# Three small transfers at the end of each attention block, moved from SyncE to GpSimd

## The chip, the cores and the metric

The kernel runs on all 8 cores of one Trainium2 chip. Each core runs the same program on its own share of the data and needs nothing from the others. Cores 0 to 3 are one die, cores 4 to 7 the other. A core has TensorE (PE), VectorE (DVE), ScalarE (ACT), GpSimd (POOL) and SyncE (SP), each with its own stream of instructions. An engine works through its stream strictly in order, and the engines meet at semaphores. Transfers between the chip's main memory and the cores' on-chip memory run on 16 DMA engines of a core; SyncE or GpSimd ask for them. In this kernel SyncE's transfers stand in the profile's queue q1 (hardware_dynamic), GpSimd's in q0 (software_dynamic).

The metric is the time in microseconds on the chip of the slowest of the 8 cores.

## The reference

One transformer layer on an input of 4 sequences of 4096 tokens and 1024 channels, with 16 heads of 64 channels and a feed-forward part of 4096 channels:

```python
def _L0_attn_ref(x, Wqkv, bqkv, Wo, bo, gamma, beta):
    qkv = (x @ Wqkv + bqkv).reshape(B, S, 3, H, D)
    ...
    q = _apply_rope(q, cos, sin)
    k = _apply_rope(k, cos, sin)
    scores = jnp.einsum('bhqd,bhkd->bhqk', q, k) / jnp.sqrt(jnp.float32(D))
    w = jax.nn.softmax(scores, axis=-1)
    attn = jnp.einsum('bhqk,bhkd->bhqd', w, v)
    ...
    h = x + attn @ Wo + bo
    return layernorm(h) * gamma + beta

def _L0_ffn_ref(x, w1, b1, w2, b2):
    h = jax.nn.gelu(jnp.einsum('bse,eh->bsh', x, w1) + b1, approximate=False)
    return jnp.einsum('bsh,he->bse', h, w2) + b2

x = x + _L0_attn_ref(_layernorm(x), Wqkv, bqkv, Wo, bo, gamma, beta)
x = x + _L0_ffn_ref(_layernorm(x), w1, b1, w2, b2)
```

## The kernel before, in words

**Share of a core.** Two cores share one sequence. A core makes the keys and values of all 4096 tokens (S), and the queries, the attention, the output projection and the feed-forward part of its own 2048 (OWN).

**Stages.** Before about 250 us the kernel normalizes the tokens and starts the projections. Then comes the long part: 32 attention blocks, each a pair of heads times a chunk of 512 queries, in the order of the list BLOCKS. A block has 32 steps (KC) of 128 keys. A step is two score matmuls on PE (line 1024), one exponential on ACT (line 1202) and, some steps later, the matmuls of the probabilities with the values (line 1051), which gather in one accumulator. A row of ones beside the values gives the sums of the softmax (the denominators) as row 64 of that accumulator. 1024 steps run one after the other. Between them stand pieces of other work: the remaining projections, the output projection and first half of the feed-forward part for tokens whose attention is finished (line 984). After the last step come the rest of these and the second half of the feed-forward part.

**What sets the order.** A function, schedule(), writes one list of events, SCHED, for all engines. Every engine walks this list from start to end and does what it has to do for a kind of event; what is not its own it passes over. So the order on an engine is that of the list, and an engine that waits at one event is late at all that follow. The kinds that matter here: "I", an item of a projection or of the feed-forward part on PE with its evacuation on VectorE; "K", squares of queries or keys on GpSimd (lines 671 to 677), and "D", their stores on SyncE; "C", a transfer on GpSimd that casts weights to bf16 (lines 575, 581, 589); "W2", the load of a cast weight on GpSimd (line 653); "X" and "XA", on GpSimd the load of a tile of x (line 598) and three elementwise operations on it (lines 609, 613, 614); "WL", a load of weights on SyncE (line 541), "FS" and "PL", the store and the load of partial sums of the feed-forward part on SyncE (lines 854 and 757).

**The end of a block** is the kind "B", with seven steps k that the list sets so many attention steps after the block's last one (END_LAGS, line 103: 6, 18, 19, 24, 31 and 33 for k = 1 to 6; 8, 11, 12, 15, 22 and 24 for the last block of a chunk of queries). In order:

- k=0, VectorE: copies the accumulator (line 1442); the accumulator is then free for the next block.
- k=1, SyncE: the transfer den<-pvcb, 4 KB, spreads the 1024 denominators from one partition over 128 partitions; it waits for the copy (semaphore pvf).
- k=2, VectorE: reciprocal (line 1447).
- k=3, SyncE: the transfer rec_s<-rec, 4 KB to main memory; it waits for the reciprocal (r8).
- k=4, SyncE: the transfer recb<-rec_s, 256 KB, reads the reciprocals back for 64 partitions; it waits for the landing of the one before (rd) and for the multiply of the block before (ao).
- k=5, VectorE: multiplies the accumulator's copy by the broadcast (line 1452, qao<-pvcb,recb).
- k=6, SyncE: stores the finished block (line 834).

VectorE also empties the accumulators of the items (line 1363 writes csn, line 1405 writes v_tm, line 1250 begins the rotation), in the order of the list, so an item's evacuation stands behind the multiply when the list has it so.

Of the kernel before, what the change touches and what calls it, by code (L numbers as in the profile page):

```python
# [321 lines left out]
def build_nc():  # L322
# [25 lines left out]
    rec_s = nc.dram_tensor("rec_s", [len(BLOCKS), 1024], F32, kind="Internal").ap()  # L348
# [9 lines left out]
    sb = Sems(nc, st)  # L358
# [40 lines left out]
    with (  # L399
# [42 lines left out]
        q_t, ao_t, pvc = qao[:, 0:1024], qao[0:64, 1024:2048], pvcb[0:65, :]  # L442
# [104 lines left out]
        def _(gpsimd):  # L547
# [45 lines left out]
            def load_x(u):  # L593
                b, k = turn(u)
                if 3 <= u < NTO - 1:
                    gpsimd.wait_ge(sb.h("l3"), u - 2)
                    gpsimd.wait_ge(sb.h("st%d" % b), 16 * (k - 1))
                gpsimd.dma_start(x_t[b], x_d[u * 128:(u + 1) * 128, :],
                                 ).then_inc(sb.h("x%d" % b), 16)
# [19 lines left out]
            for kind, i, k in SCHED:  # L619
# [5 lines left out]
                if kind == "W0":  # L625
                    gpsimd.wait_ge(sb.h("scr"), step)
                    if i == 0:
                        gpsimd.wait_ge(sb.h("item"), NBASE)
                        gpsimd.wait_ge(sb.h("evac"), NBASE)
                        gpsimd.wait_ge(sb.h("nsq"), len(ITS))  # L630
                        for par in range(2):
                            gpsimd.wait_ge(sb.h("kq%d" % par), 128 * len(ITS) // 2)
                        gpsimd.wait_ge(sb.h("pv"), PV_COUNT[8 * KC - 1])
                        gpsimd.wait_ge(sb.h("wc0"), 64)
                    if i < 4:
                        gpsimd.dma_start(
                            wo_t[:, i * 2048:(i + 1) * 2048],
                            wob_s[:, i * 2048:(i + 1) * 2048]).then_inc(sb.h("wol"), 16)
                    else:
                        src, dst = ((bo_d, bo_t), (gam_d, gam_t[:, :]), (bet_d, bet_t[:, :]))[i - 4]  # L640
                        gpsimd.dma_start(dst, src).then_inc(sb.h("vec"), 16)
                if kind == "X":
                    load_x(i)
                if kind == "XA":
# [83 lines left out]
        def _(sync):  # L728
# [44 lines left out]
            for kind, i, k in SCHED:  # L773
# [29 lines left out]
                if kind == "Q":  # L803
                    p, qi = BLOCKS[i]
# [7 lines left out]
                    ).then_inc(sb.h("qd%d" % (i % 2)), 16)  # L812


                if kind == "B" and k == 1:
                    sync.wait_ge(sb.h("pvf"), i + 1)
                    sync.dma_start(den8[:, :], pvc[64:65, :]).then_inc(sb.h("d8"), 16)
                if kind == "B" and k == 3:
                    sync.wait_ge(sb.h("r8"), i + 1)
                    sync.dma_start(  # L820
                        rec_s[i, :].rearrange("(p u) -> p u", u=8), rec8[:, :],
                    ).then_inc(sb.h("rd"), 16)
                if kind == "B" and k == 4:
                    sync.wait_ge(sb.h("rd"), 16 * (i + 1))
                    if i >= 1:
                        sync.wait_ge(sb.h("ao"), i)
                    sync.dma_start(
                        recb[0:64, :], rec_s[i, :].partition_broadcast(64),
                    ).then_inc(sb.h("rb"), 16)
                if kind == "B" and k == 6:  # L830
                    p, qi = BLOCKS[i]
                    sync.wait_ge(sb.h("ao"), i + 1)
# [404 lines left out]
        def _(vector):  # L1237
# [74 lines left out]
            for kind, i, k in SCHED:  # L1312
# [35 lines left out]
                if kind == "R" and k == 1:  # L1348
# [5 lines left out]
                        ALU.mult, ALU.mult).then_inc(sb.h("nb"), 1)  # L1354
                if kind == "I" and whole(i, k) and i >= NBASE:
                    what, _, arg = ITEMS[i]
                    vector.wait_ge(sb.h("item"), i + 1)
                    if what == "O":
# [211 lines left out]
```

## Time and profile before

| What | Value |
|---|---|
| Median of 3 runs | 1671.71 us (1667.86 to 1671.87) |
| The profiled execution's own time | 1677.59 us |
| Its span (core 5, the slowest) | 1676.1 us |
| Spans of the 8 cores | 1662.8 to 1676.1 us |
| Granted TensorE clock of the cores | 0.984 to 0.990 |
| Busy: PE | 1563.0 us, 93% |
| Busy: ACT | 1267.5 us, 76% |
| Busy: DVE | 652.9 us, 39% |
| Busy: POOL | 432.7 us, 26% |
| Queue q1 (asked for by SyncE) | 97472 packets, 168.70 MB |
| Queue q0 (asked for by GpSimd) | 42912 packets, 88.09 MB |

The profile is of one execution, on its slowest core. The span runs from the first to the last instruction; the execution's own time is 1.5 us longer. A busy time is summed over the whole span, so a low share of an engine says nothing of one place. In a timeline, a number in square brackets is the idle time of that engine just before the instruction, with the work that ended it. A landing is the time from the issue of a transfer to its completion.

### The profile page before, as it was taken

What the parts mean: (1) busy time and instruction counts of PE and PEld (TensorE: products, weight loads), DVE (VectorE), ACT (ScalarE), POOL (GpSimd) and SP (SyncE); (2) the same over time, 40 slices, a digit from 0 to 9 for tenths busy, and PEclk for the clock granted to TensorE, in tenths of its full rate; (3) what the DMA queues carried; (4) which work ended last, traced back from release to release, by engine and by line L of the source; (5) the groups of instructions that cost most, each with busy time, mean ns of one, the idle gap of its engine ahead of it and who ended that gap; (6) DMA issues with size and microseconds to landing.
All of it is one profiled execution on the core that took longest, in us unless ns stands there. A gap on an engine that the chain in (4) does not pass through costs nothing.

```text
span 1676.1 us, 35901 instructions; the slowest of 8 cores (1662.8 to 1676.1 us)
## 1 busy us (share of the span) xinstructions
PE 1563.0 (93%) x11876; PEld 785.3 (47%) x11876; DVE 652.9 (39%) x913; ACT 1267.5 (76%) x1288; POOL 432.7 (26%) x420
## 2 busy tenths in 40 slices
PE   3898999898999999788999999999999989999997
PEld 1443555454555554333445554555555434444443
DVE  3895577444443666100542354221632123410001
ACT  3464999798999999999999998999999933350210
POOL 0564243243311243003301421001424031032101
PEclk9999999999999999999999999999999999999999
DMA  9987665989822344324547764435566587593512
GB/s 225 285 227 195 179 155 146 150 125 134 141 89 80 118 132 122 86 58 87 132 97 185 182 154 132 139 122 174 151 198 220 182 263 244 170 301 124 164 38 76
DMA packets 140556, 259.10 MB, mean 155 GB/s; under 512 B 41824, under 2 KB 84960, under 8 KB 136288
## 3 DMA queue, kind: packets, MB, share of 16 engines
q1 hardware_dynamic: 97472, 168.70, 33.4%
q0 software_dynamic: 42912, 88.09, 24.1%
q8 instruction: 109, 1.79, 0.5%
q14 instruction: 63, 0.52, 0.1%
HBM read 214.52 MB, written 77.73 MB: 174 GB/s over the span
## 4 chain that ended last, share of the span: by engine, by line
PE 68%; ACT 11%; DMA 8%; issue 6%; DVE 6%; SPq 1%; ACTq 0%; DVEq 0%; POOL 0%; POOLq 0%
PE ps L1051 19%; PE ps L984 19%; PE ps L1077 12%; ACT ring L1202 10%; PE ps L1024 9%; PE ps L1121 3%; DMA wbuf<-wv 3%; PE ps L974 2%; DMA rec_s<-rec 1%; DMA recb<-rec_s 1%; DMA csn<-pre_s 1%; SPq L800 1%; DMA pre_s<-csn 1%; PE ps L1095 1%; PE ps L997 1%
## 5 line engine op out<-in xcount | busy, mean ns | idle before, releaser
L1202 ACT ACTIVATE ring<-ps,negB_t 128x1024 bf16<-128x1024 f32 x1024 | 1097.3, 1118 | 80.6 <-PE ps L1024 63.9
L1051 PE MATMUL ps<-ring,v_tm 64*65 64x512 bf16 x4096 | 623.6, 378 | 1.1 <-ACT ring L1202 0.5
L1024 PE MATMUL ps<-qao,k_fm 64*128 64x512 bf16 x2048 | 414.6, 379 | 36.6 <-ACT ring L1202 35.5
L1051 PEld LDWEIGHTS ps<-ring,v_tm 64*65 64x65 bf16 x4096 | 245.6, 107 | 220.9 <-issue 94.2
L1024 PEld LDWEIGHTS ps<-qao,k_fm 64*128 64x128 bf16 x2048 | 126.1, 94 | 167.0 <-issue 100.0
L984 PE MATMUL ps<-k_fm,wbuf 64*128 64x512 bf16 x1376 | 198.8, 379 | 3.3 <-DVE csn L1363 3.1
L1363 DVE COPY csn<-ps 128x1024 f32<-128x1024 f32 x48 | 58.8, 1225 | 244.4 <-PE ps L984 233.3
L671 POOL TENSOR_TENSOR sq_t<-stg 128x512 bf16<-128x512 bf16 x48 | 54.4, 1133 | 241.3 <-DVE stg L1265 238.8
L984 PEld LDWEIGHTS ps<-k_fm,wbuf 64*128 64x128 bf16 x1376 | 80.9, 94 | 71.6 <-issue 37.3
L1461 DVE TENSOR_TENSOR pvcb<-ps,pvcb 128x1024 f32<-128x1024 f32 x8 | 9.8, 1222 | 214.5 <-PE ps L1077 193.4
L1250 DVE TENSOR_SCALAR rope_t<-ps,bkq_s 128x512 f32<-128x512 f32 x36 | 27.2, 755 | 141.8 <-PE ps L984 141.7
L1442 DVE COPY pvcb<-ps 65x1024 f32<-65x1024 f32 x32 | 39.0, 1220 | 99.3 <-PE ps L1051 99.3
L984 PE MATMUL ps<-k_fm,lnT 64*128 64x512 bf16 x512 | 73.6, 376 | 0.0
L974 PE MATMUL ps<-wbuf,lnT 128*128 128x512 bf16 x256 | 60.6, 385 | 6.1 <-DMA wbuf<-wv 6.1
L589 POOL DMA_DIRECT2D w2b_s<-w x32 | 17.0, 530 | 190.7 <-PE ps L1024 190.7
L1452 DVE TENSOR_TENSOR qao<-pvcb,recb 64x1024 bf16<-64x1024 f32 x32 | 41.6, 1301 | 55.5 <-DMA recb<-rec_s 55.5
L984 PE MATMUL ps<-lnT,k_fm 64*128 64x512 bf16 x384 | 57.4, 391 | 5.3 <-DVE v_tm L1405 4.7
L1405 DVE TENSOR_TENSOR v_tm<-ps,bvb_s 128x512 bf16<-128x512 f32 x64 | 41.3, 688 | 53.1 <-PE ps L984 45.2
L677 POOL TENSOR_TENSOR sq_s<-sq_t 128x512 bf16<-128x512 bf16 x48 | 56.1, 1168 | 10.0 <-POOL sq_t L672 8.1
L1137 ACT COPY lnT<-ps 128x1024 bf16<-128x1024 bf16 x32 | 32.3, 1009 | 33.9 <-PE ps L920 33.5
L984 PE MATMUL ps<-lnT,wbuf 64*128 64x512 bf16 x384 | 55.0, 376 | 0.3 <-DVE negB_t L1433 0.3
L653 POOL DMA_DIRECT2D k_fm<-w2b_s x16 | 8.8, 549 | 162.4 <-PE ps L1024 162.0
(168 smaller groups left out, 1778.2 us busy)
## 6 DMA issues: line engine op xcount, KB each, us to landing
wbuf<-w1b_s SPq DMA_DIRECT2D x54, 512.0 KB, 4.4
pre_s<-csn SPq DMA_DIRECT2D x48, 512.0 KB, 5.2
lnT<-ln_s POOLq DMA_DIRECT2D x20, 1024.0 KB, 6.0
k_fm<-pre_s SPq DMA_DIRECT2D x27, 512.0 KB, 6.8
k_fm<-x SPq DMA_DIRECT2D x24, 512.0 KB, 12.3
csn<-pre_s SPq DMA_DIRECT2D x21, 512.0 KB, 8.2
csn<-csk SPq DMA_DIRECT2D x32, 256.0 KB, 3.0
csn<-snk SPq DMA_DIRECT2D x32, 256.0 KB, 4.1
```

The lines of the kernel that those rows point to most:

```text
L671: gpsimd.tensor_mul(sq_t[:, 0:512], e, e).then_inc(sb.h("sqa"), 1)
L677: gpsimd.tensor_add(sq_s[:, (it % 2) * 512:(it % 2) * 512 + 512], sq_t[:, 0:512], sq_t[:, 512:1024]).then_inc(sb.h("sqs"), 1)
L974: last = tensor.matmul(banks(i)[k], lhs, rhs, start=(dc == 0), stop=(dc == NDC - 1))
L984: last = tensor.matmul(banks(i)[y], lhs, rhs, start=(dc == 0 and k == 0), stop=(dc == NDC - 1 and k == 5), tile_position=(half.start, 0))
L1024: last = tensor.matmul(ps[:, b:b + 512], k_fm[half, p * S + kc * 128:p * S + kc * 128 + 128], q_t[half, (j % 2) * 512:(j % 2) * 512 + 512] ...
L1051: last = tensor.matmul(pv_b[hh][0:65, :], v_tm[half, v0:v0 + 65], ring[half, r0:r0 + 512], start=(kc == 0 and k == 0), stop=(kc == KC - 1 ...
L1077: last = tensor.matmul(ps[:, b:b + 512], h1_at(q, hc)[:, tok:tok + 128], w2_at(hc)[:, h * 512:(h + 1) * 512], start=(hc == 0), stop=(hc == ...
L1121: last = tensor.matmul(ps[:, b:b + 512], lhs, rhs, start=(dc == 0), stop=(dc == NDC - 1))
L1202: scalar.activation(ring[:, (n % RING) * 1024:(n % RING) * 1024 + 1024], ps[:, b:b + 1024], AF.Exp, bias=negB_t[:, p:p + 1], scale=0.125). ...
L1363: vector.tensor_copy(csn[:, (arg % 2) * 1024:(arg % 2) * 1024 + 1024], pair(i),).then_inc(sb.h("evac"), 1)
L1405: last = vector.tensor_add(v_r[:, 4 * vv:4 * vv + 4, kc + y, :].rearrange("p pr (h u) -> p pr h u", u=65)[:, :, :, 0:64], b.rearrange("p ( ...
L1452: vector.tensor_tensor(ao_t, pvc[0:64, :], recb[0:64, :], ALU.mult).then_inc(sb.h("ao"), 1)
```

## The change

The three branches of k=1, k=3 and k=4 of the kind "B" stand in GpSimd's walk of the list instead of SyncE's, with the same waits, the same addresses and the same semaphores. VectorE's steps and SyncE's store (k=6) stay. The other streams, PE, ACT and DVE, have the same instructions in the same order as before.

```diff
--- before.py
+++ after.py
@@ -639,6 +639,21 @@
                     else:
                         src, dst = ((bo_d, bo_t), (gam_d, gam_t[:, :]), (bet_d, bet_t[:, :]))[i - 4]
                         gpsimd.dma_start(dst, src).then_inc(sb.h("vec"), 16)
+                if kind == "B" and k == 1:
+                    gpsimd.wait_ge(sb.h("pvf"), i + 1)
+                    gpsimd.dma_start(den8[:, :], pvc[64:65, :]).then_inc(sb.h("d8"), 16)
+                if kind == "B" and k == 3:
+                    gpsimd.wait_ge(sb.h("r8"), i + 1)
+                    gpsimd.dma_start(
+                        rec_s[i, :].rearrange("(p u) -> p u", u=8), rec8[:, :],
+                    ).then_inc(sb.h("rd"), 16)
+                if kind == "B" and k == 4:
+                    gpsimd.wait_ge(sb.h("rd"), 16 * (i + 1))
+                    if i >= 1:
+                        gpsimd.wait_ge(sb.h("ao"), i)
+                    gpsimd.dma_start(
+                        recb[0:64, :], rec_s[i, :].partition_broadcast(64),
+                    ).then_inc(sb.h("rb"), 16)
                 if kind == "X":
                     load_x(i)
                 if kind == "XA":
@@ -812,21 +827,6 @@
                     ).then_inc(sb.h("qd%d" % (i % 2)), 16)
 
 
-                if kind == "B" and k == 1:
-                    sync.wait_ge(sb.h("pvf"), i + 1)
-                    sync.dma_start(den8[:, :], pvc[64:65, :]).then_inc(sb.h("d8"), 16)
-                if kind == "B" and k == 3:
-                    sync.wait_ge(sb.h("r8"), i + 1)
-                    sync.dma_start(
-                        rec_s[i, :].rearrange("(p u) -> p u", u=8), rec8[:, :],
-                    ).then_inc(sb.h("rd"), 16)
-                if kind == "B" and k == 4:
-                    sync.wait_ge(sb.h("rd"), 16 * (i + 1))
-                    if i >= 1:
-                        sync.wait_ge(sb.h("ao"), i)
-                    sync.dma_start(
-                        recb[0:64, :], rec_s[i, :].partition_broadcast(64),
-                    ).then_inc(sb.h("rb"), 16)
                 if kind == "B" and k == 6:
                     p, qi = BLOCKS[i]
                     sync.wait_ge(sb.h("ao"), i + 1)
```

GpSimd's stream at the end of block 4 (counted from 0), before. The rows are a load of weights, casts of the feed-forward weights (w1b_s), and the squares of the event "K"; scr counts score steps of PE.

```order
L549 DMA wbuf<-wkq 128x8x512
L581 DMA w1b_s<-w 128x4x256 [waits scr] x3
L671 TENSOR_TENSOR sq_t<-stg 128x512 [waits rope,sqs]
L672 TENSOR_TENSOR sq_t<-stg 128x512
L677 TENSOR_TENSOR sq_s<-sq_t 128x512 [waits sqa,sqb,nsq]
L581 DMA w1b_s<-w 128x4x256 [waits scr] x4
```

The same place now. den, rec_s and recb are the three moved transfers.

```order
L549 DMA wbuf<-wkq 128x8x512
L581 DMA w1b_s<-w 128x4x256 [waits scr] x2
L644 DMA den<-pvcb 128x1x8 [waits pvf]
L581 DMA w1b_s<-w 128x4x256 [waits scr]
L686 TENSOR_TENSOR sq_t<-stg 128x512 [waits rope,sqs]
L687 TENSOR_TENSOR sq_t<-stg 128x512
L692 TENSOR_TENSOR sq_s<-sq_t 128x512 [waits sqa,sqb,nsq]
L581 DMA w1b_s<-w 128x4x256 [waits scr] x2
L647 DMA rec_s<-rec 128x8 [waits r8]
L581 DMA w1b_s<-w 128x4x256 [waits scr]
L654 DMA recb<-rec_s 64x1024 [waits rd,ao]
L581 DMA w1b_s<-w 128x4x256 [waits scr]
```

Each of the three now has casts ahead of it and behind it on the same engine and queue.

GpSimd's stream at the end of block 28, before: loads of cast weights (w2b_s), the load of a tile of x and the three operations of "XA".

```order
L653 DMA k_fm<-w2b_s 128x1024 [waits scr] x3
L653 DMA v_tm<-w2b_s 128x1024 [waits scr]
L598 DMA v_tm<-x 128x1024 [waits l3,st1]
L609 TENSOR_SCALAR rope_t<-v_tm,rstd,nb 128x1024 [waits x1,tvw]
L613 TENSOR_TENSOR rope_t<-rope_t,v_tm 128x1024 [waits ba]
L614 TENSOR_TENSOR v_tm<-v_tm,bet_s 128x1024
L653 DMA v_tm<-w2b_s 128x1024 [waits scr] x3
```

The same place now:

```order
L668 DMA k_fm<-w2b_s 128x1024 [waits scr] x3
L647 DMA rec_s<-rec 128x8 [waits r8]
L668 DMA v_tm<-w2b_s 128x1024 [waits scr]
L598 DMA v_tm<-x 128x1024 [waits l3,st1]
L609 TENSOR_SCALAR rope_t<-v_tm,rstd,nb 128x1024 [waits x1,tvw]
L613 TENSOR_TENSOR rope_t<-rope_t,v_tm 128x1024 [waits ba]
L614 TENSOR_TENSOR v_tm<-v_tm,bet_s 128x1024
L654 DMA recb<-rec_s 64x1024 [waits rd,ao]
L668 DMA v_tm<-w2b_s 128x1024 [waits scr] x3
```

The broadcast recb stands behind the x load and the three operations, which wait for that load (x1).

SyncE's stream after the end of the last block, before:

```order
L817 DMA den<-pvcb 128x1x8 [waits pvf]
L541 DMA wbuf<-w1b_s 128x2048 [waits item]
L820 DMA rec_s<-rec 128x8 [waits r8]
L854 DMA pre_s<-csn 128x1024 [waits evac]
L757 DMA k_fm<-pre_s 128x1024 [waits gl]
L827 DMA recb<-rec_s 64x1024 [waits rd,ao]
L854 DMA pre_s<-csn 128x1024 [waits evac]
```

The same place now:

```order
L541 DMA wbuf<-w1b_s 128x2048 [waits item]
L854 DMA pre_s<-csn 128x1024 [waits evac]
L772 DMA k_fm<-pre_s 128x1024 [waits gl]
L854 DMA pre_s<-csn 128x1024 [waits evac]
L772 DMA k_fm<-pre_s 128x1024 [waits gl]
```

The stores and loads of the partial sums (pre_s) follow one another directly.

## Rows read from the trace of the kernel before

**Rows 1.** Page, part 4: share of the final chain by engine and line.

```profile
PE ps L1051 19%; PE ps L984 19%; PE ps L1077 12%; ACT ring L1202 10%; PE ps L1024 9%; PE ps L1121 3%; DMA wbuf<-wv 3%; PE ps L974 2%; DMA rec_s<-rec 1%; DMA recb<-rec_s 1%; DMA csn<-pre_s 1%; SPq L800 1%; DMA pre_s<-csn 1%; PE ps L1095 1%; PE ps L997 1%
```

**Rows 2.** Chain of waits, 255 to 420 us: start us, us, what.

```profile
300.76 10.10 DMA rec_s<-rec
310.98 5.61 DMA recb<-rec_s
...
387.20 9.45 DMA recb<-rec_s
```

**Rows 3.** Timeline of PE: start, us, engine, line, operation, count [idle before <-releaser].

```profile
319.44 0.16 PE L1004 MATMUL ps<-nbr_t,avg 32*128 32x4 bf16 x1 [4.28 <-DVE v_tm L1405]
...
399.82 1.01 PE L984 MATMUL ps<-lnT,k_fm 64*128 64x512 bf16 x3 [4.65 <-DVE v_tm L1405]
```

**Rows 4.** Timeline of POOL (GpSimd), 1184 to 1190 us.

```profile
1187.19 0.59 POOL L598 DMA_DIRECT2D v_tm<-x  x1 [1.30 <-PE ps L1024]
```

**Rows 5.** DMA view, whole run: transfer, issuer, count, KB each, median us to landing.

```profile
wbuf<-w1b_s SPq DMA_DIRECT2D x54, 512.0 KB, 4.4
...
lnT<-wob_s POOLq DMA_DIRECT2D x4, 512.0 KB, 4.2
...
recb<-rec_s SPq DMA_DIRECT2D x32, 256.0 KB, 4.0
```

**Rows 6.** DMA view, five windows of 0.1 to 0.3 us, in order of time.

```profile
wob_s<-wo POOLq DMA_DIRECT2D x1, 512.0 KB, 14.7
...
w1b_s<-w POOLq DMA_DIRECT2D x1, 256.0 KB, 22.1
...
w1b_s<-w POOLq DMA_DIRECT2D x1, 256.0 KB, 15.0
...
w1b_s<-w POOLq DMA_DIRECT2D x1, 256.0 KB, 13.4
...
v_tm<-x POOLq DMA_DIRECT2D x1, 512.0 KB, 4.1
```

**Rows 7.** Timeline of DVE (VectorE), 375 to 384 us.

```profile
383.17 0.75 DVE L1250 TENSOR_SCALAR rope_t<-ps,bkq_s 128x512 f32<-128x512 f32 x1 [7.62 <-PE ps L984]
```

**Rows 8.** Timeline of DVE, 700 to 727 us.

```profile
724.57 1.22 DVE L1442 COPY pvcb<-ps 65x1024 f32<-65x1024 f32 x1 [20.20 <-PE ps L1051]
```

**Rows 9.** Timelines of DVE and PE, 1190 to 1196 us.

```profile
1190.71 1.21 DVE L1452 TENSOR_TENSOR qao<-pvcb,recb 64x1024 bf16<-64x1024 f32 x1
...
1193.39 1.23 DVE L1363 COPY csn<-ps 128x1024 f32<-128x1024 f32 x1
...
1194.86 0.61 PE L908 MATMUL ps<-ident_b,stg 128*128 128x128 bf16 x8 [1.09 <-DVE csn L1363]
```

**Rows 10.** Timelines of POOL, DVE and PE, 1261 to 1271 us.

```profile
1261.43 1.19 POOL L609 TENSOR_SCALAR rope_t<-v_tm,rstd,nb 128x1024 f32<-128x1024 f32 x1 [5.94 <-DMA v_tm<-x]
...
1268.36 1.67 POOL L653 DMA_DIRECT2D v_tm<-w2b_s  x3
...
1263.55 2.65 DVE L1452 TENSOR_TENSOR qao<-pvcb,recb 64x1024 bf16<-64x1024 f32 x1 [3.54 <-DMA recb<-rec_s]
1267.66 1.23 DVE L1363 COPY csn<-ps 128x1024 f32<-128x1024 f32 x1 [1.47 <-PE ps L984]
...
1270.34 0.84 PE L984 MATMUL ps<-k_fm,wbuf 64*128 64x512 bf16 x6
```

**Rows 11.** Timelines of SP (SyncE), DVE and PE, 1348 to 1381 us.

```profile
1349.68 0.47 SPq L827 DMA_DIRECT2D recb<-rec_s  x1
1350.24 0.52 SPq L854 DMA_DIRECT2D pre_s<-csn  x1
...
1348.11 1.22 DVE L1363 COPY csn<-ps 128x1024 f32<-128x1024 f32 x1 [2.12 <-PE ps L968]
...
1356.43 1.22 DVE L1363 COPY csn<-ps 128x1024 f32<-128x1024 f32 x1 [3.65 <-DMA pre_s<-csn]
...
1379.01 2.29 PE L1077 MATMUL ps<-v_tm,ring 128*128 128x512 bf16 x5 [5.67 <-ACT ring L1212]
```

## The prediction

> **What bounds the kernel now.** I read first the busy shares in the table above: PE works for 1563.0 of 1676.1 us, so the time is TensorE's work plus its pauses, and a transfer counts only where it makes PE late. Second, the chain that ended last, which is mostly work of PE, with the middle and last of the three moved transfers (rec_s<-rec, recb<-rec_s) at 1% each [rows 1]. Third, the chain of the stretch 255 to 420 us, where pieces of these transfers run one behind the other: the middle one of block 2 (counted from 0) took 10.10 us for 4 KB, the last one 5.61 us and landed at 316.59; the last one of block 4 took 9.45 us and landed at 396.65 [rows 2]. Fourth, the timeline of PE there: pauses of 4.28 us at 319.44 and 4.65 us at 399.82, each released by VectorE, which had stood waiting for that broadcast [rows 3]. These are the only places in which the moved transfers hold PE now. In the other 30 blocks they are early enough, and the question is whether GpSimd makes them late.
>
> **What moves.** 96 transfers (32 blocks times 3) change queue and issuing engine; no semaphore, no tensor and no arithmetic changes. The queue q1 loses them, q0 gets them. GpSimd walks the same list of events, so each lands behind whatever GpSimd has ahead of it in the list: weight casts, x loads, squares, three elementwise operations of a row tile. SyncE in turn no longer stands at their waits. GpSimd pays the issue: 0.59 us for one of its own transfers [rows 4], so 96 x 0.59 = 57 us, on an engine that is idle for three quarters of the span (432.7 of 1676.1 busy). I cost that at nothing, except at the three places below.
>
> **The kind of queue.** 512 KB asked for by SyncE landed after 4.4 us, 512 KB asked for by GpSimd after 4.2 us, and the 256 KB broadcast by SyncE after 4.0 us [rows 5]. I take no difference, with bounds of -0.2 and +1.0 us a transfer. The Trainium skill ("DMA: Bandwidth & Descriptors", the table at its top) gives a first byte after about 1 us from GpSimd and 0.6 us from SyncE; by it, an estimate, two exposed transfers would cost 0.8 us more. No row here shows that difference.
>
> **The stretch of the weight casts, blocks 2 and 4.** Here q0 is full. A cast asked for by GpSimd at about 296.4 landed 14.7 us later, at 311.1; others asked for at 361.4, 375.6 and 380.1 landed after 22.1, 15.0 and 13.4 us, at 383.5, 390.6 and 393.5 (the first four of [rows 6]). Their landings follow their order, so a small transfer put behind them on q0 lands when they do. For block 2 the middle transfer lands just behind the cast, at 311.5, and the broadcast, with 4.5 us (between the median 4.0 and the 5.61 it had), at 316.1 instead of 316.59: 0.5 us gained from the 4.28 pause. For block 4 the first transfer lands behind the cast of 383.5, far later than now, and the reciprocal slips behind it. VectorE's next work of that stretch starts at 383.17 after 7.62 us of idleness [rows 7], so the slip is under a microsecond and inside the slack that evacuations have (1.45 us, below). The middle transfer follows the cast of 390.6 and lands at 391.1; the broadcast, again 4.5 us with its issue, at 395.6 instead of 396.65: 1.0 us gained from the 4.65 pause. Together -1.5. The bounds: if the broadcast too must wait for the queue at the pace of the casts it is 3.1 us late in block 4 and 2.4 us in block 2; if the queue runs empty, because GpSimd stands at the new waits and asks for fewer casts, both pauses go: -8.9.
>
> **The middle of the run.** From block 8 to 25, and for 27 and 29 to 30, GpSimd has either nothing ahead of the transfers or VectorE has slack: at block 14's end VectorE had waited 20.20 us for work [rows 8], so that a broadcast 5 to 13 us late (blocks 13 to 15, behind casts that wait for scores) is covered. If that cover were gone the delay would show in full.
>
> **Block 26.** The broadcast now stands on GpSimd right behind an x load, asked for at 1187.19 and landing after 4.1 us, at 1191.3 [rows 4, 6]. On q0 behind it the broadcast lands at 1192.2 (0.9 after it, since both together are 768 KB). VectorE starts the multiply at 1190.71 and goes on without a break to the evacuation at 1193.39, for which PE waits already: 1.09 us of pause at 1194.86 [rows 9]. Multiply at 1192.3 instead, so +1.6; bounds 1.1 (the broadcast gets through with the load) and 2.7 (it lands 2.1 after the load, as that of block 4 after its cast).
>
> **Block 28.** GpSimd has the x load and the three operations of the row tile between the middle transfer and the broadcast. These start at 1261.43, after 5.94 us of waiting for the load, and the next transfer on GpSimd goes out at 1268.36 [rows 10]. The broadcast takes that place; I estimate 1267.5 for its issue, since the three operations differ by about a microsecond from one tile to the next, and 1268.4 as the latest. It lands 4.0 later, at 1271.5. VectorE multiplied at 1263.55, having waited 3.54 for the broadcast, and evacuated at 1267.66; PE takes that up at 1270.34, 1.45 us after the evacuation's end at 1268.89 [rows 10]. With the multiply at 1271.6 and its 1.2 us the evacuation starts at 1272.8: 5.1 late, less 1.45 of slack, is +3.7. Bounds 2.6 and 6.2 (issue between 1267.0 and 1268.4, transfer between 3.4 and 5).
>
> **The tail, block 31.** SyncE stands at the broadcast's wait and issues it at 1349.68; the store of a finished tile follows at 1350.24, although VectorE had it ready at 1349.33 (1348.11 + 1.22). That tile comes back at 1356.43, after 3.65 us of VectorE idleness, and the chain goes from there to the last pause, 5.67 us at 1379.01 [rows 11]. Without SyncE's wait the store goes 0.8 earlier: -0.8, bounds -0.9 and 0.
>
> **The sum.** -1.5 + 1.6 + 3.7 - 0.8 = +3.0 on the profiled execution's 1677.6, so 1680.6. That execution stands 5.9 us above the median of the three runs, 1671.7; the same step from the median gives 1674.7.
>
> **Rivals.** First, slower: q0's backlog takes all three transfers of a block at the pace of the casts. For it speaks that casts took 13 to 22 us to land [rows 6]; against it that the broadcast is asked for after the backlog has mostly been served. It decides as soon as the broadcast lands more than 3 us behind the cast ahead of it. Then blocks 2 and 4 cost 2.4 + 3.1 and the late reciprocal 1.0: +6.5, with +1.6 + 3.7 - 0.8 it is +11.0, 1682.7. Second, faster: GpSimd's waits hold back the casts, q0 drains and the pauses 4.28 and 4.65 vanish, with the late blocks at their lower ends: -8.9 + 3.7 - 0.8 = -6.0, 1665.7. For it speaks that on q1 these 4 KB took 10 us [rows 2], against it that the casts already asked for stay ahead. Third, the change does nothing at the early and late blocks, since VectorE and PE have more slack than I read: only the tail, -0.8, 1670.9.
> The Trainium skill says in "DMA: Bandwidth & Descriptors", section "Issuing engines are not separate DMA queues", that transfers of all engines run on the same 16 DMA engines and interleave, so that another issuing engine only saves time in issuing. By that rule the third rival would hold in the early blocks. The landings in order on q0 [rows 6] speak against reading it so where the queue is full.
>
> **How the numbers follow.** Chances: forecast 0.47 (own range 1671 to 1678), first rival 0.28, second 0.12, third 0.13. A measurement of this kernel tells 0.3%, 5.0 us, from no change: 1666.7 to 1676.7. Faster: 0.08 from the second rival and 0.01 of the forecast. Slower: 0.28 from the first and 0.12 of the forecast, whose upper bounds pass 1676.7. The rest, 0.51, is the same: 0.34 + 0.13 + 0.04. The range 1665.5 to 1685 leaves out some 0.06 below and 0.10 above.
>
> **What would show it.** Right: in the timeline of GpSimd the broadcast of block 28 behind the three operations at about 1267, VectorE's multiply 8 us later than now, and a new pause of PE near 1274; a longer pause near 1195; the pauses at 319 and 400 within 1 us of the present ones; SyncE's store in the tail directly after its evacuation. Wrong: pauses at 319 and 400 that grow by 2 us or more (first rival) or go (second), blocks 26 and 28 without a new pause (third), or any pause of PE in blocks 13 to 15, which I cost at nothing.

## The result, and the profile after

The changed kernel is slower by 0.73% (ratio 1.0073, 95% interval 1.0046 to 1.0100), and in a second measurement, taken later beside other kernels, by 0.55% (1.0055, 1.0028 to 1.0081): 9 to 12 us. In the first measurement two runs took 1682.95 and 1685.30 us against 1667.86 to 1671.87 of before; the other three of the five, in which at least one die ran at a lower clock (with them the median is 1722.34 us), are left out. By the ratio the time is about 1683 us, in the forecast range (1665.5 to 1685) near its upper end, and beyond the 5 us within which the forecast had seen it as likeliest.

The profiled execution took 1685.3 us (span 1683.8 us, core 1 the slowest; spans of the cores 1669.4 to 1683.8, clocks 0.986 to 0.989). From its page, the busy times and the two queues:

```profile
PE 1564.1 (93%) x11876; PEld 785.8 (47%) x11876; DVE 647.2 (38%) x913; ACT 1266.6 (75%) x1288; POOL 485.2 (29%) x516
...
q1 hardware_dynamic: 85696, 160.05, 30.8%
q0 software_dynamic: 47520, 96.75, 26.3%
```

PE works as long as before (1563.0). POOL works 52.5 us more for its 96 new issues, and 8.7 MB went from q1 to q0. That is the change, as meant. The time is in PE's pauses, and where they are can be read without knowing what caused them. I took from each core's timeline the start of VectorE's copy of the accumulator (L1442) at every block's end. Between two such copies lies a fixed amount of work, so the difference to the kernel before, as a mean over the 8 cores, shows where the time went. In us; a column "16-17" goes from the copy of block 16 to that of block 18. (The blocks begin well before the "about 250 us" named above: the copy of block 0 stands at 203.5 us.)

| Kernel | to 0 | 0-1 | 2 | 3-5 | 6-15 | 16-17 | 18-20 | 21-23 | 24-25 | 26-27 | 28-30 | 31 to end |
|---|---|---|---|---|---|---|---|---|---|---|---|---|
| before, first profile (absolute) | 203.5 | 74.4 | 40.1 | 115.5 | 351.8 | 72.7 | 108.0 | 115.9 | 71.5 | 75.8 | 106.4 | 334.2 |
| changed, first profile | -2.0 | -0.5 | +1.8 | -1.1 | -0.2 | +4.7 | 0.0 | -5.5 | 0.0 | +5.4 | +3.4 | +0.7 |
| e10_after_again (changed, second profile) | -1.3 | -0.5 | -0.1 | -1.7 | -0.2 | +5.1 | 0.0 | -5.5 | 0.0 | +4.6 | +4.7 | +3.4 |
| e9_before_again (before, second profile) | -2.1 | -0.2 | -0.6 | -1.2 | -0.1 | +0.1 | 0.0 | -0.9 | 0.0 | 0.0 | 0.0 | +2.4 |

The last row is the same kernel twice. From block 6 on it repeats itself to a tenth of a microsecond, but for 0.9 us at blocks 21 to 23; in the first 435 us and behind block 31 a column moves by 0.2 to 2.4 us. So three losses and a gain are real, at 16-17, 26-27, 28-30 and 21-23; what happened in blocks 2 to 5 and in the tail is no larger than the 2 to 3 us by which two profiles of one kernel, before or changed, differ there.

**Block 28**, core 1, timelines of POOL, DVE and PE, which answer to [rows 10]:

```profile
1263.55 1.19 POOL L609 TENSOR_SCALAR rope_t<-v_tm,rstd,nb 128x1024 f32<-128x1024 f32 x1 [4.68 <-DMA v_tm<-x]
...
1267.20 2.34 POOL L614 TENSOR_TENSOR v_tm<-v_tm,bet_s 128x1024 f32<-128x1024 f32 x1
1269.49 0.58 POOL L654 DMA_DIRECT2D recb<-rec_s  x1
...
1273.22 1.22 DVE L1452 TENSOR_TENSOR qao<-pvcb,recb 64x1024 bf16<-64x1024 f32 x1 [9.86 <-DMA recb<-rec_s]
1274.37 1.21 DVE L1363 COPY csn<-ps 128x1024 f32<-128x1024 f32 x1
...
1276.04 0.82 PE L984 MATMUL ps<-k_fm,wbuf 64*128 64x512 bf16 x6 [2.15 <-DVE csn L1363]
```

As forecast: the broadcast goes out when the third operation ends, VectorE waits 9.86 us for it instead of 3.54, the evacuation stands behind the multiply, and PE pauses, by 2.15 us on this core and by 1.9 to 3.6 us on the eight.

**Block 26**, core 1, which answers to [rows 4, 9]: POOL, DVE and PE, and from the DMA view the landings of the x load and of the broadcast.

```profile
1185.32 0.59 POOL L598 DMA_DIRECT2D v_tm<-x  x1 [1.18 <-DVE stg L1308]
1185.90 0.53 POOL L654 DMA_DIRECT2D recb<-rec_s  x1
...
1192.53 1.22 DVE L1452 TENSOR_TENSOR qao<-pvcb,recb 64x1024 bf16<-64x1024 f32 x1 [3.49 <-DMA recb<-rec_s]
...
1195.21 1.22 DVE L1363 COPY csn<-ps 128x1024 f32<-128x1024 f32 x1
...
1196.69 0.73 PE L908 MATMUL ps<-ident_b,stg 128*128 128x128 bf16 x8 [4.86 <-DVE csn L1363]
1197.35 1.92 PE L1051 MATMUL ps<-ring,v_tm 64*65 64x512 bf16 x8
```

```profile
v_tm<-x POOLq DMA_DIRECT2D x1, 512.0 KB, 5.9
recb<-rec_s POOLq DMA_DIRECT2D x1, 256.0 KB, 6.5
```

The broadcast stands right behind the x load, as forecast. It goes out 29.0 us after the block's copy, where SyncE asked for it 18.3 us after (core 5): 10.7 us later, where 9.5 us of cover stood between its old landing and the multiply. By its place in the stream alone it would be little over 1 us late. But it also takes 6.5 us to land instead of 3.9, and the pause of PE is 4.86 instead of 1.09. The last line of the timeline shows a second price: eight matmuls that take 1.05 us elsewhere take 1.92 behind the pause, where the granted clock is 0.66 for 5 us.

**Block 16**, which the forecast counted among those that cost nothing. Core 5, POOL, DVE and PE; then the view by windows of the same core (window, us; busy time and count of PE, PEld, DVE, ACT, POOL; granted clock; DMA share; GB/s):

```profile
809.43 0.60 POOL L598 DMA_DIRECT2D v_tm<-x  x1 [3.25 <-PE ps L1024]
810.03 0.53 POOL L589 DMA_DIRECT2D w2b_s<-w  x1
810.56 0.53 POOL L654 DMA_DIRECT2D recb<-rec_s  x1
...
816.79 1.22 DVE L1452 TENSOR_TENSOR qao<-pvcb,recb 64x1024 bf16<-64x1024 f32 x1 [4.31 <-DMA recb<-rec_s]
...
820.35 0.82 PE L984 MATMUL ps<-lnT,sq_t 64*128 64x512 bf16 x6 [3.21 <-DVE k_fm L1325]
```

```profile
817.00:820.40 3.40, 0.19 (x4) 0.08 (x4) 3.30 (x6) 0.70 (x3) 0.12 (x1) 1.00 0.19 53
820.40:825.00 4.60, 4.38 (x26) 1.57 (x28) 1.62 (x2) 3.98 (x4) 4.45 (x3) 0.64 0.99 321
825.00:830.00 5.00, 5.00 (x48) 2.36 (x44) 1.22 (x1) 4.03 (x4) 3.18 (x4) 0.99 0.50 86
```

The same mechanism as at block 26: an x load and a weight cast directly ahead on GpSimd, VectorE waiting 4.31 us for the broadcast with evacuations behind it, and 3.21 us of pause. In the 4.6 us behind the pause the granted clock is 0.64, a mixture of the two levels 1.0 (2.4 GHz) and 0.5 (1.2 GHz), and PE runs 26 matmuls where the next 5 us hold 48. So a pause can be paid almost twice: on this core 3.21 us at 820 became 6.1 us over blocks 16 and 17. As a mean of the eight cores 2.7 us more of pauses became 4.7.

**Blocks 21 to 23**, a gain that nobody forecast. In the kernel before, core 1, POOL, DVE and PE:

```profile
1003.22 2.35 POOL L613 TENSOR_TENSOR stg<-stg,v_tm 128x1024 f32<-128x1024 f32 x1
1005.52 3.33 POOL L614 TENSOR_TENSOR v_tm<-v_tm,bet_s 128x1024 f32<-128x1024 f32 x1
...
1003.30 3.34 DVE L1293 SCALAR_TENSOR_TENSOR rope_t<-rope_t,mv,bvb_s 128x1024 f32<-128x1024 f32 x1 [0.17 <-DVE mv L1283]
1006.75 3.19 DVE L1298 SCALAR_TENSOR_TENSOR v_tm<-rope_t,rs,v_tm 128x1024 f32<-128x1024 f32 x1
...
1013.36 0.82 PE L984 MATMUL ps<-k_fm,wbuf 64*128 64x512 bf16 x6 [3.39 <-DVE csn L1363]
```

The same place in the changed kernel, core 1, DVE:

```profile
1015.71 1.28 DVE L1293 SCALAR_TENSOR_TENSOR rope_t<-rope_t,mv,bvb_s 128x1024 f32<-128x1024 f32 x1 [0.17 <-DVE mv L1283]
1017.10 1.28 DVE L1298 SCALAR_TENSOR_TENSOR v_tm<-rope_t,rs,v_tm 128x1024 f32<-128x1024 f32 x1
```

Two operations of a layer norm took 3.34 and 3.19 us beside two of GpSimd's operations, and take 1.28 us each without them. The 4 us that this costs made an evacuation late. PE then paused for 2 to 3.4 us in every core at attention step 748 (block 23 by steps), and ran slowly behind it. GpSimd was there with the three operations of the ninth x tile, which the list has only at step 861; nothing had held it back, and it reached them at step 741. In the changed kernel it stops at every block's end and reaches them at step 851.

That is 4.7 of the 5.5 us. The other 0.8 us, at block 21, come from the same meeting of the two engines, but from a moved transfer. In the kernel before, core 1, and then in the changed one, core 1:

```profile
966.11 2.43 DVE L1298 SCALAR_TENSOR_TENSOR v_tm<-stg,rs,v_tm 128x1024 f32<-128x1024 f32 x1
```

```profile
979.44 0.55 POOL L644 DMA_DIRECT2D den<-pvcb  x1
979.30 1.28 DVE L1298 SCALAR_TENSOR_TENSOR v_tm<-stg,rs,v_tm 128x1024 f32<-128x1024 f32 x1
```

Before, GpSimd's operation L609 began at 966.26, beside VectorE's. Now the issue of the block's first transfer stands ahead of it, VectorE starts first, and it is GpSimd's operation, at 980.03, that takes longer (1.62 us for 1.19). A pause of PE of 0.61 us at 971.99 is gone with it.

**The tail**, core 1, SP and DVE, which answers to [rows 11]:

```profile
1355.08 0.32 SPq L854 DMA_DIRECT2D pre_s<-csn  x1
...
1358.53 0.32 SPq L854 DMA_DIRECT2D pre_s<-csn  x1
...
1360.69 1.23 DVE L1363 COPY csn<-ps 128x1024 f32<-128x1024 f32 x1 [2.23 <-PE ps L968]
1364.71 1.22 DVE L1452 TENSOR_TENSOR qao<-pvcb,recb 64x1024 bf16<-64x1024 f32 x1 [2.79 <-DMA recb<-rec_s]
1365.85 1.21 DVE L1363 COPY csn<-ps 128x1024 f32<-128x1024 f32 x1
```

SyncE's stores now follow the evacuations at once, and VectorE no longer waits for a store before the fourth evacuation (2.23 us for PE instead of 3.65 for the transfer). But then it waits 2.79 us for the broadcast, and the next evacuation stands behind that.

### The profile page after: what moved, and what is told of

It is laid out like the page before. It is cut to its first block, busy times and chain, and to the rows that moved or that the text cites. A ratio compares the mean times of both kernels' runs of the same rounds, so it can differ in the third digit from the quotient of the medians.

```text
span 1683.8 us, 35901 instructions; the slowest of 8 cores (1669.4 to 1683.8 us)
## 1 busy us (share of the span) xinstructions
PE 1564.1 (93%) x11876; PEld 785.8 (47%) x11876; DVE 647.2 (38%) x913; ACT 1266.6 (75%) x1288; POOL 485.2 (29%) x516
## 4 chain that ended last, share of the span: by engine, by line
PE 70%; ACT 11%; DMA 9%; issue 5%; DVE 3%; POOL 0%; ACTq 0%; SPq 0%; DVEq 0%; POOLq 0%
PE ps L1051 20%; PE ps L984 19%; PE ps L1077 12%; ACT ring L1202 10%; PE ps L1024 10%; PE ps L974 4%; PE ps L1121 3%; DMA wbuf<-wv 2%; DMA den<-pvcb 2%; DMA recb<-rec_s 2%; DMA rec_s<-rec 1%; DMA csn<-pre_s 1%; PE ps L997 1%; PE ps L1095 1%; PE ps L920 1%
## 5 line engine op out<-in xcount | busy, mean ns | idle before, releaser
L1442 DVE COPY pvcb<-ps 65x1024 f32<-65x1024 f32 x32 | 39.0, 1219 | 69.1 <-PE ps L1051 69.1
L647 POOL DMA_DIRECT2D rec_s<-rec x32 | 17.7, 555 | 138.6 <-DVE rec L1447 134.1
```

## The experiments

All edits are to the kernel before unless another is named; the three branches are those of the diff above. Ratios are to the kernel before on the same chip in the same job, with 95% intervals; stages in us as in the table above:

| Kernel | ratio | 2 | 3-5 | 16-17 | 21-23 | 26-27 | 28-30 |
|---|---|---|---|---|---|---|---|
| e1_bcast_only | 1.0046 (1.0029 to 1.0064) | +0.1 | -2.2 | +4.8 | -4.7 | +4.8 | +3.9 |
| e2_first_two | 0.9986 (0.9972 to 1.0001) | -0.4 | -1.4 | +0.1 | -5.5 | 0.0 | 0.0 |
| e3_wait_only | 0.9959 (0.9943 to 0.9975) | +0.2 | -1.4 | +0.2 | -4.7 | 0.0 | 0.0 |
| e4_keep_three | 0.9981 (0.9965 to 0.9997) | +0.5 | -1.4 | +0.6 | -5.5 | 0.0 | 0.0 |
| e5_bcast_early | 0.9990 (0.9977 to 1.0004) | -1.1 | -3.0 | +2.2 | -5.3 | +1.2 | +3.4 |
| e6_wait_casts_later | 0.9994 (0.9979 to 1.0009) | -3.7 | +2.2 | +0.2 | -4.7 | 0.0 | 0.0 |
| e7_only_three | 1.0084 (1.0066 to 1.0101) | +1.2 | -1.9 | +4.4 | -1.2 | +5.5 | +5.4 |
| e8_hold_one_tile | 0.9968 (0.9936 to 1.0000) | -0.2 | -1.6 | +0.3 | -4.7 | 0.0 | 0.0 |
| e10_after_again | 1.0055 (1.0028 to 1.0081) | -0.1 | -1.7 | +5.1 | -5.5 | +4.6 | +4.7 |
| e11_wait_again | 0.9979 (0.9952 to 1.0006) | -0.7 | -1.5 | +0.2 | -4.7 | 0.0 | 0.0 |

**Which of the three transfers.**

```diff
+ def on_pool(k, i):              # true: in GpSimd's walk; false: with SyncE, as before
+     return k == 4               # e1: the broadcast;   e2: return k in (1, 3)
```

> Only the broadcast (k=4) is asked for by GpSimd; the two 4 KB transfers stay with SyncE. My theory: the loss comes from the place of the broadcast in GpSimd's stream (behind the casts at block 2, behind the x load at 16 and 26, behind the three operations at 28), and each new pause of PE is paid a second time by the granted clock. Then by stages, mean of the 8 cores against before: blocks 16 and 17 together +4.7, blocks 26 and 27 +5.3, blocks 28 to 30 +3.4, block 2 between +1 and +2.4, and the gain of 5.5 at blocks 21 to 23 stays, because GpSimd still stops at every block end; in all +9 to +10 us, about 1680. Rival (every transfer through GpSimd is late by a fixed amount, whichever it is): one third of the transfers moved, about a third of the changed kernel's 8.7 us, +3, with small amounts at every block.

> Only the two 4 KB transfers (k=1, k=3) are asked for by GpSimd; the broadcast stays with SyncE. My theory: no loss at blocks 16, 26 and 28 (0 within 0.5 us each), the gain of 5.5 us at blocks 21 to 23 stays, block 2 loses up to 1.8 since its middle transfer stands behind casts, block 4 gains up to 0.7; in all -4 to -5 us, 1666 to 1667. Rival (fixed lateness per transfer): two thirds of 8.7, +6, about 1677.

e1 has the whole loss (1.0046) with a third of the transfers, and has it at the three places alone; beside these and the gain at 21-23, the stages from block 6 to 30 move by 0.1 us at most. At block 2, where +1 to +2.4 were expected of it, it has +0.1. e2 has none of the loss, and keeps the gain. Timeline of PE at block 26 in e1, core 2:

```profile
1194.25 0.94 PE L927 MATMUL ps<-ident_b,stg 128*128 128x128 bf16 x8 [4.13 <-DVE csn L1382]
```

A fixed lateness per transfer through GpSimd is refuted: by that rival e1 would have a third and e2 two thirds of the loss. e2's measured ratio, -2.3 us, is less than the 4 to 5 forecast, and its interval just reaches 1.

The kind of queue can also be read directly. DMA view, 540 to 700 us (blocks 9 to 13, a quiet stretch), first before:

```profile
recb<-rec_s SPq DMA_DIRECT2D x5, 256.0 KB, 3.4
den<-pvcb SPq DMA_DIRECT2D x5, 4.0 KB, 1.9
```

and in the changed kernel:

```profile
recb<-rec_s POOLq DMA_DIRECT2D x4, 256.0 KB, 3.5
den<-pvcb POOLq DMA_DIRECT2D x5, 4.0 KB, 2.0
```

A tenth of a microsecond. The Trainium skill ("DMA: Bandwidth & Descriptors", the table at its top) has about 1 us and 0.6 us to the first byte, 0.4 apart; here the measurement decides.

**Which blocks.** In e4 the three transfers of blocks 16, 26 and 28 go back to SyncE; in e7 only these go to GpSimd. The semaphores d8, rd and rb then exist twice, once for each engine.

```diff
+ def on_pool(k, i):
+     return i not in (16, 26, 28)      # e4;   e7: return i in (16, 26, 28)
```

> The changed kernel, but the three transfers of blocks 16, 26 and 28 stay with SyncE (with semaphores of their own); those of the other 29 blocks are asked for by GpSimd. My theory: the losses at 16 to 17 (+4.7), 26 to 27 (+5.3) and 28 to 30 (+3.4) go to 0 within 0.5 each, the gain of 5.5 stays, block 2 keeps +1.8 and block 4 -0.7; in all -4 to -5 us, 1666 to 1667. Rival (fixed lateness per transfer): 29 of 32 blocks keep theirs, +8, about 1679.

> The opposite of e4_keep_three: only the three transfers of blocks 16, 26 and 28 are asked for by GpSimd, those of the other 29 blocks stay with SyncE. Theory 1 (each of these three places pays by itself, and the gain at blocks 21 to 23 needs GpSimd held at the ends of blocks 20 to 25): +4.8 at blocks 16 and 17, +5.3 at 26 and 27, +3.4 at 28 to 30, 0 elsewhere, no gain at 21 to 23: +13.5 us, ratio 1.008. Theory 2 (they are only late because GpSimd is held at the ends of the blocks before and arrives there late): much less than that at the three places, under half, ratio below 1.004.

The three blocks are the whole loss. In e4 all three stages are back (+0.6, 0.0, 0.0), and with 87 of 96 transfers on GpSimd the kernel is faster than before, not slower, though by 3 us and not by the 4 to 5 expected. In e7 nine transfers alone cost 0.84%, what was forecast. Timeline of PE at block 26, e4 (core 6):

```profile
1186.73 0.61 PE L932 MATMUL ps<-ident_b,stg 128*128 128x128 bf16 x8 [1.11 <-DVE csn L1387]
```

and e7 (core 5):

```profile
1193.72 1.01 PE L932 MATMUL ps<-ident_b,stg 128*128 128x128 bf16 x8 [4.60 <-DVE csn L1387]
```

One number missed: 28-30 cost 5.4 in e7 instead of 3.4.

**Where the gain comes from.**

```diff
+ if kind == "B" and k == 1:                       # e3, e11: in GpSimd's walk, nothing issued
+     gpsimd.wait_ge(sb.h("pvf"), i + 1)
```
```diff
  if kind == "X":
+     if i == 8:                                   # e8: the ninth x tile alone
+         gpsimd.wait_ge(sb.h("pvf"), 26)
      load_x(i)
```

> The kernel before, all transfers with SyncE, and one wait added on GpSimd: at k=1 of each block it waits for VectorE's copy of the accumulator (pvf), and issues nothing there. It tells where the gain at blocks 21 to 23 comes from. My theory: in the kernel before GpSimd runs ahead of the list and works on the x tile of a much later place (three operations at attention step 741), beside two VectorE operations that then take 3.3 and 3.2 us instead of 1.28; that makes an evacuation late and PE pause, and held back by a wait GpSimd does it at step 851. Then -5.5 us at blocks 21 to 23 and nothing elsewhere: 1665 to 1666. Rival (the gain comes from the moved transfers, a freer SyncE queue or an earlier broadcast): no gain here, 1671.

> The kernel before with one single wait more: GpSimd's load of the ninth x tile (event X 8, which the list has at attention step 853 and GpSimd reached at step 736) waits for the accumulator's copy of block 25. Theory 1 (the gain at blocks 21 to 23 is that this tile's three operations no longer run beside VectorE's two): -5.5 us at blocks 21 to 23 (the same as with a wait at every block end), 0 elsewhere, ratio about 0.9965. Theory 2 (being held at every block end matters, for the casts or the queues): less than half of it, and the two slow VectorE operations stay.

> e3_wait_only once more, beside e8_hold_one_tile: -4.7 to -5.5 us at blocks 21 to 23 in its profile and a ratio of 0.996 to 0.997 if its time was not by chance; if that was chance, the interval holds 1.

All three give -4.7 us at blocks 21 to 23 and nothing elsewhere in the loop, without moving a transfer. The difference to the -5.5 forecast is the 0.8 us at block 21: VectorE's operation there takes 2.43 us in e3 and e8 as before, and 1.28 only where the first transfer is moved (e2, e4 and the changed kernel). Against the second profile of the kernel before, the 4.7 are 3.8. Timeline of DVE at that place in e8, core 1:

```profile
1005.93 1.28 DVE L1295 SCALAR_TENSOR_TENSOR rope_t<-rope_t,mv,bvb_s 128x1024 f32<-128x1024 f32 x1 [0.17 <-DVE mv L1285]
1007.31 1.29 DVE L1300 SCALAR_TENSOR_TENSOR v_tm<-rope_t,rs,v_tm 128x1024 f32<-128x1024 f32 x1
```

So all but 0.8 us of the gain is not of the moved transfers. It is the order in which GpSimd reaches one x tile, and a single wait brings it. In time: 0.9959 (e3), 0.9979 (e11, the same kernel again) and 0.9968 (e8). The first interval excludes 1, the third just reaches it, the second holds it; together with a stage that has the same -4.7 in all three, I take a gain of 0.2 to 0.4% as real.

**Is it the place in the stream or the queue.** In the changed kernel, the broadcast is asked for directly behind the middle transfer:

```diff
- if kind == "B" and k == 4:
+ if kind == "B" and k == 3:
      gpsimd.wait_ge(sb.h("rd"), 16 * (i + 1))
```

> The changed kernel, but GpSimd asks for the broadcast (k=4) right after the middle transfer (at k=3, with the same waits), so ahead of the x loads and the three operations that stand between them in its stream. Theory 1 (the place in GpSimd's stream makes the broadcast late): blocks 16 and 17 and blocks 26 and 27 back to 0 within 0.5 us, blocks 28 to 30 between 0 and +1 (the middle transfer there takes 6 us to land), the gain of 5.5 us at blocks 21 to 23 stays; against the kernel before -4 to -6 us in the block loop, ratio about 0.997. Theory 2 (a broadcast asked for by GpSimd is late because of its queue): the losses of +4.8, +5.3 and +3.4 stay, ratio 1.005.

Half of it held. At blocks 16 and 26 the broadcast now goes out 20 to 21 us after the copy instead of 29, lands after 3.5 to 4.7 us instead of 5.5 to 6.8 (all cores), and VectorE no longer waits for it; 26-27 falls from +5.4 to +1.2. It is still on GpSimd's queue, so the lateness came from its place, in the stream and behind the x load, and not from the kind of queue. But GpSimd now stands at the landing of the middle transfer with the x tile behind it, and the forecasts of 0 for 16-17 and 0 to +1 for 28-30 are wrong. At 28-30 four cores lose nothing and four lose 4.3 to 8.5 us. Block 29 shows why. POOL and DVE, core 6:

```profile
1286.02 1.67 POOL L668 DMA_DIRECT2D k_fm<-w2b_s  x3
1287.68 0.55 POOL L647 DMA_DIRECT2D rec_s<-rec  x1
1295.79 0.53 POOL L654 DMA_DIRECT2D recb<-rec_s  x1 [7.56 <-PE ps L1024]
...
1299.96 1.22 DVE L1452 TENSOR_TENSOR qao<-pvcb,recb 64x1024 bf16<-64x1024 f32 x1 [12.55 <-DMA recb<-rec_s]
```

The reciprocal was ready at 1278.6 and its transfer went out 9 us later, behind an x tile and three loads that had themselves been held up. The wait went from one block's broadcast to the next block's middle transfer: in one stream, either the tile or the block's end is late. On the four cores that lose, the middle transfer goes out 24.3 to 25.6 us after the block's copy, on the other four 17.3 to 22.3 us. The +2.2 at 16-17 is another thing. GpSimd's three operations come later there and meet VectorE. DVE and PE, core 6:

```profile
808.66 2.15 DVE L1308 TENSOR_SCALAR rope_t<-v_tm,mv,rs 128x1024 bf16<-128x1024 f32 x1 [1.21 <-ACT rs L1176]
...
814.20 0.39 PE L1024 MATMUL ps<-qao,k_fm 64*128 64x512 bf16 x2 [1.81 <-ACT ring L1202]
```

VectorE's operation takes 2.15 us beside GpSimd's L614 (807.92 to 810.26); at the same place in the kernel before, without it, it took 0.81 (core 5). What follows is late, ScalarE waits 0.87 us for VectorE, and PE waits 1.81 us for ScalarE's exponential where it waited 0.84 before. The pauses and the slower clock behind them (0.66 to 0.73) make up the +2.2. The +1.2 at 26-27 begins in the same way, with a pause of 1.0 us behind the same operation, which again takes 2.15 us.

**Do the casts slow the small transfers of block 2.** On top of e3:

```diff
- if t in (2, 6) and 13 <= c < 31:
-     ev.append(("C", 2 * (c - 13) + (t == 6), 0))
+ if t in (2, 6) and 19 <= c < 37:
+     ev.append(("C", 2 * (c - 19) + (t == 6), 0))
```

> The kernel before with GpSimd's wait for the accumulator's copy at k=1 (as in e3_wait_only), and the casts of the output and first feed-forward weights begin 48 attention steps later in the list, behind the end of block 2 instead of beside it. Theory 1 (the 4 KB transfers of block 2 took 9 to 10 us because the casts keep the DMA engines busy): block 2's pause of about 4 us at 318 us goes or shrinks to under 1 us, together with the slow clock behind it, -4 to -6 us at blocks 2 to 3, those of blocks 4 to 6 stay within 2 us, and the gain of 4.7 at blocks 21 to 23 stays: ratio 0.992 to 0.995. Theory 2 (they are slow for another reason, such as SyncE's own loads and stores): the pause stays, ratio as that of e3_wait_only, 0.996.

Yes for block 2. DMA view, three windows of 0.2 us at 289.4, 297.3 and 299.0 us, core 6; before these three took 9.3, 10.1 and 5.6 us:

```profile
den<-pvcb SPq DMA_DIRECT2D x1, 4.0 KB, 2.0
...
rec_s<-rec SPq DMA_DIRECT2D x1, 4.0 KB, 1.6
...
recb<-rec_s SPq DMA_DIRECT2D x1, 256.0 KB, 3.4
```

The pause of 4.28 us is down to 1.46 (on all eight cores), and block 2 is 3.7 us shorter. But the casts now run where other loads do, the stage 3-5 is longer by what block 2 gained (+2.2 against -1.4 in e3), and in time nothing is left of it: 0.9994, where 0.992 to 0.995 was expected. It lies above e3's ratio of 0.9959; which part of the profile that is stays open.

**How far a kernel repeats itself.**

> The changed kernel once more. It tells which of its stage differences repeat. Theory 1 (the late broadcasts at 16, 26, 28 and the absent pause at 21 to 23 are fixed by the order, the early blocks vary from one execution to the next): +4.7, +5.3, +3.4 and -5.5 again within 0.7 us each, while blocks 2 to 6, the 200 us before block 0 and the part behind block 31 move by 1 us or more from its first profile; ratio 1.005 to 1.009. Theory 2 (block 2 pays for its transfers standing behind casts): +1.8 at block 2 again within 0.5.

> The kernel before once more, for a second profile: how far the same kernel's stages move. Theory 1: under 0.3 us in each of blocks 7 to 30, and 1 to 2 us in the part before block 0, in blocks 2 to 6 and behind block 31. Theory 2 (all stages repeat): under 0.5 us everywhere, so that the early differences of the other runs are effects of their edits.

The stages of the loop repeat (28-30 less well, +3.4 and +4.7: the clock behind the pause was lower on three cores in the first profile and on six in the second), those of the first 435 us and of the tail don't. Block 2's +1.8 of the first profile did not come back (-0.1), nor in e4, which moves the same transfers there (+0.5). The expectation for before was wrong in one place: blocks 21 to 23 moved by 0.9 us.

## Why the prediction was right or wrong

The time fell into the range, and the likeliest case (no difference to be told, +3.0) was not what came: 9 to 12 us. Of the four terms of +3.0 one came out near its size, one was mis-sized, and two lie within what the kernel does by itself; a loss and a gain of about 5 us each were left out. That these two nearly cancel, and that the time so stayed in the range, is luck.

- **Block 28, +3.7, bounds 2.6 to 6.2:** right mechanism, +3.4 and +4.7 in the two profiles, but the size is in part luck. The broadcast went out when the three operations ended, at 1269.49 on a core whose copy of block 28 is 3.4 us later than in the rows of before; so it left at 1266.1 by their time, not at 1267.5, and took 3.6 us, not 4.0. The pause was 2.15 us there and 2.7 and 3.2 as a mean of the eight cores in the two profiles. The rest is the slow clock, which the term did not hold.
- **Block 26, +1.6, bounds 1.1 to 2.7:** right mechanism, term mis-sized, +5.4 and +4.6. Two parts failed. The x load was given the 4.1 us to land that it took before; with the broadcast behind it on the queue it took 5.9 (5.1 to 6.4 on the eight cores). The broadcast did land close behind it, 0.9 to 1.3 us where 0.9 was forecast. So VectorE started some 4 us late, and the pause grew by 3.8 us (4.86 less 1.09), not by 1.6. And the step took a pause at its own length, where the slow clock behind it added the rest of the +5.4, 1.6 us. The pauses of before in [rows 3] were already of this kind: the granted clock was 0.50 for 4.6 us behind the first and 0.69 behind the second.
- **"The middle of the run", 0:** wrong at block 16, +4.7 and +5.1. The step looked at blocks where VectorE idles for 20 us and passed this one by, though GpSimd's stream has the same thing there as at 26, an x load just ahead of the broadcast. Blocks 13 to 15, where the cover was named, did hold: -0.2 together, with broadcasts asked for 4 to 13 us later.
- **Blocks 21 to 23, nothing:** the step asked only where the moved transfers hold PE now, and so left out a pause of 3.07 us on core 5 that GpSimd's own work caused. The change moves when GpSimd does that work: -5.5 us.
- **Blocks 2 and 4, -1.5, and the first rival there, +6.5:** the net is open within 1 to 2 us. The casts do slow the small transfers (e6), as all readings assumed, and on q0 these land in their order: on core 5 of the changed kernel block 2's middle transfer lands at 307.22, 0.2 us behind the cast ahead of it, and block 4's first transfer takes 22.1 us and lands 1.1 us behind its cast. The +11.0 of the first rival is near the measured time, for another reason; its mechanism would put 6.5 us at blocks 2 to 5, and there the changed kernel stands at +0.7 and -1.8, the kernel before at 0 and -1.8.
- **The second rival, -6.0:** refuted in its mechanism; the pause near 318 us stays in all cores. The one near 398 is 0.8 us or longer in four of the eight cores, in both profiles; in the kernel before it was so in seven, and in four of its second profile.
- **The third rival, -0.8:** refuted by the pauses at blocks 26 and 28. The Trainium skill's rule ("DMA: Bandwidth & Descriptors", section "Issuing engines are not separate DMA queues") is that another issuing engine saves only issuing time. It agrees with the quiet stretch, 3.4 against 3.5 us, and with blocks 6 to 15 at -0.2. It doesn't decide here, since the three losses come from what is ahead of a transfer in GpSimd's stream and on its queue.
- **The tail, -0.8:** the store went out when it should, and the 3.65 us of [rows 11], which were VectorE's wait for a store to land and not for a tile to come back, are gone; a new wait of 2.79 us for the broadcast took its place. The two profiles give +0.7 and +3.4, and the same kernel differs by 2.4 there, so the net is open.
- **GpSimd's issues cost nothing:** right. 52.5 us were forecast as 57, and in the loop outside the three places only the 0.8 us is seen that one of them saves at block 21.

## What to carry to other kernels

Where a transfer moves to another engine, its price is set by what stands ahead of it in that engine's stream and on its queue at each place: go through every place, by a list, and not from the stretches that look busy. Look as well at what the moved waits do to the engine's own work, since an engine that used to run ahead will now be held; that can cost or, as here, give back part of what the transfers cost. A pause of TensorE can cost more than its length: at block 26 pauses of 3.7 us more, as a mean, cost 5.4.

## What the runs showed of the hardware

**VectorE and GpSimd took turns in these operations.** In the four rows of blocks 21 to 23 VectorE starts at 1003.30, 0.08 us after GpSimd's 2.35 us operation. If it does nothing until that ends, about 1005.5, and then takes its 1.28 us, it ends at 1006.8; it ended at 1006.64. GpSimd's next operation, with 3.33 us instead of 2.35, then carries 1.0 us of waiting, and VectorE's next, with 3.19 instead of 1.28, 1.9 us. They take turns, whole instructions at a time. The whole profile of before, all eight cores, says the same: this kind of operation of VectorE (SCALAR_TENSOR_TENSOR, 128x1024) took 1.28 or 1.29 us in the 215 cases without an elementwise operation of GpSimd beside it, and 1.47 to 3.34 us in the 41 cases with one; in each of the 41 it ended 1.08 or 1.09 us after the operation of GpSimd that it met first. The Trainium skill ("SBUF — State Buffer", section "SBUF: two separate sides") says this of the port pair that the two engines share: it is locked and not divided, and whichever starts first has it for its whole instruction, when a VectorE operation with two SBUF inputs meets a GpSimd operation that reads SBUF. The trace agrees in the turns, by the numbers above. Who came first can't always be told from it: at block 21 VectorE's record begins 0.15 us ahead of GpSimd's (966.11 and 966.26), and VectorE is the one that waits.

**A short pause can lower the granted clock.** Behind the pause of 3.21 us at 820 the granted clock was 0.64 for 4.6 us, then 0.99. Behind the pause of 1.09 us that the kernel before has at block 26 [rows 9], the eight matmuls that take 1.92 us in the changed kernel take their usual 1.05. The length of the pause alone does not decide. At block 28 of the changed kernel five of the eight cores kept a clock of 1.00 behind pauses of 1.93 to 2.99 us, and three fell to 0.66 to 0.70 over the next 5 us behind pauses of 2.49 to 3.55. In the kernel before, core 3 fell to 0.66 behind a pause of 0.83 us at 818.28.
